# Differential attention on one core: key tiles in five batches instead of six, and no joining addition before the row sums

## The chip, the cores and the metric

One core of a Trainium2 chip runs the whole model block as one program. The metric is the device time of one execution in microseconds (us), as the median of several runs. The change touches one stage of the program, the differential attention; the others are as they were.

## The reference, cut to what matters

The block is a differential attention layer, then a second layer with causal attention, a linear recurrence and feed-forward parts. The stage in question computes this, for 2 images, 8 heads and N = 2304 positions, with two score maps for each head:

```python
attn1 = jax.nn.softmax(jnp.einsum('bhnd,bhmd->bhnm', Q1, K1) * scale, axis=-1)
attn2 = jax.nn.softmax(jnp.einsum('bhnd,bhmd->bhnm', Q2, K2) * scale, axis=-1)
...
out = jnp.einsum('bhnm,bhmd->bhnd', attn1 - lam * attn2, V)
```

Q1, Q2, K1, K2 have 32 columns for each head and V has 64. Both maps need their own row maximum (for a safe exponential) and their own row sum (to divide by).

## The kernel before, in words

**Tiling.** A chunk is 384 queries of one head. There are 16 heads with 6 chunks each, so 96 chunks, and each goes over 18 tiles of 128 keys. Scores lie with the keys on the partitions and the queries in the free dimension, for both maps (j = 0, 1).

**What each engine does for a chunk.**
- TensorE (PE) makes 36 score tiles into a ring of four PSUM banks (`score`, L417), and 30 matmuls into three other banks from which the row maxima of a later chunk are taken (`max_of`, L428; 24 are 512 wide, 6 are 256 wide). It places the negative maxima as an extra row of the queries (`rows`, L436). It multiplies probabilities by values into `out_ps`, map 0 in the left 64 columns of the array and map 1 in the right 64 (`pv_batch`, L453). It adds up the partitions of the row sums with a matmul by ones (`sums`, L463).
- ScalarE (ACT) takes exponentials of the score tiles into the buffers `probs` (L507), places the rows (L514), and takes out the product (L521) and the sums (L528).
- VectorE (DVE) reduces the maxima (L587), adds up 4 of the 18 tiles' probabilities with three additions (`add_up`, L610), inverts the sums (L618) and multiplies the chunk before by them (`normalise`, L626).
- GpSimd (POOL) adds up the other 14 tiles with 13 additions (L661), and then joins its own sum and DVE's in `row_sum` (L667). `NPOOL` is the number of its additions for a chunk, 14.
- SyncE (SP) loads, stores, and sends the row sums through DRAM so that they can be inverted on all partitions.

**Order.** Every engine runs through the same list of batches e of three key tiles, six for a chunk (b = 0 to 5). In step e PE issues the scores of batch e + 1 with five maximum matmuls among them (`scores_and_maxes`), then, at b = 4, the rows of the next chunk, then the products of batch e, then, at b = 1, the sums of the chunk before. DVE reduces the maxima of the step and then, by b, does an addition (after b = 1, 3 and 5), an inversion (b = 2) or the normalising multiplication (b = 4). A maximum matmul waits until DVE has reduced the one three places before it. The `probs` buffers are nine; ScalarE waits for the product and the addition that last read one before it overwrites it. The sums matmul waits for POOL's joining addition:

```python
pe.wait_ge(s_accp, (q + 1) * NPOOL)
```

Of the kernel before, what the change touches and what calls it, by code (L numbers as in the profile page):

```python
# [13 lines left out]
P = 128  # L14
# [224 lines left out]
def differential_attention(nc, qk_hi, qk_lo, v_rows, lambdas, ident, row_sums, row_factors, o_rows):  # L239
# [20 lines left out]
    SCALE = HD ** -0.5  # L260
    on_dve = [g for g in range(STEPS) if g % 4 == 3]
# [3 lines left out]
    TOTAL = CHUNKS * BATCHES  # L265

    def span(q):
# [23 lines left out]
    for e in range(-1, TOTAL):  # L291
        if e + 1 < TOTAL:
            for i in range(BATCH):
                for j in range(2):
                    slot["score", BATCH * (e + 1) + i, j] = len(slot)
        q, b = divmod(e, BATCHES)
        if b == ROWS_AT and 0 <= q < CHUNKS - 1:
            for j in range(2):
                slot["row", q + 1, j] = len(slot)
        if b == SUMS_AT and q > 0:  # L300
            slot["sum", q - 1] = len(slot)
    slot["sum", CHUNKS - 1] = len(slot)

    with ExitStack() as ctx:
# [4 lines left out]
        probs = [sb(f"probs{i}", [P, 2, WIDE]) for i in range(PBUF)]  # L309
        run_pool, row_sum, run_dve, sum_dve = (sb(n, [P, 2, WIDE]) for n in ("run_pool", "row_sum", "run_dve", "sum_dve"))  # L310
        maxes = [sb(f"maxes{i}", [P, 2, WIDE // P, PARTS_OF_KEYS]) for i in range(2)]
        neg_max = [sb(f"neg_max{i}", [P, 2, WIDE // P], F32R) for i in range(NEGS)]
        out_sb = sb("out", [P, WIDE])
        sums_sb = sb("sums", [P, WIDE])
        compact = sb("compact", [P, 2 * WIDE // P])
# [27 lines left out]
        with nc.Block() as block:  # L343
            @block.sync
            def _(sp):
# [17 lines left out]
                def invert_sums(q):  # L363
                    w = span(q)[1]
                    sums_of, factors_of = row_sums[0:2 * w], row_factors[0:2 * w]
                    sp.wait_ge(s_taken, slot["sum", q] + 1)
                    sp.dma_start(sums_of.rearrange("(j n) -> j n", j=2), sums_sb[0:P:VD, 0:w]).then_inc(s_sums, 16)
# [33 lines left out]
            def _(pe):  # L401
                pe.wait_ge(s_ones, 9)
                pe.wait_ge(s_ident, 1)
# [37 lines left out]
                def pv_batch(e):  # L441
                    q, b = divmod(e, BATCHES)
                    n, w = q // PER_HEAD, span(q)[1]
                    if b == 0:
                        if q % PER_HEAD == 0:
                            pe.wait_ge(s_vs, n + 1)
                        if q > 0:
                            pe.wait_ge(s_oev, q)
                    for tile in range(BATCH * e, BATCH * e + BATCH):
                        g = tile % STEPS  # L450
                        pe.wait_ge(s_taken, slot["score", tile, 1] + 1)
                        for j in range(2):
                            mm = pe.matmul(out_ps[VD * j:VD * (j + 1), 0:w], vs[n % 2][:, g, j, :],  # L453
                                           probs[g % PBUF][:, j, 0:w], start=g == 0, stop=g == STEPS - 1,
                                           tile_position=(0, VD * j))
# [37 lines left out]
            def _(act):  # L493
                def exps(tile):
                    q, g = divmod(tile, STEPS)
                    w = span(q)[1]
                    if tile >= PBUF:
                        bq, back = divmod(tile - PBUF, STEPS)
                        act.wait_ge(s_pv, (tile - PBUF) // BATCH + 1)
                        if back in on_pool:  # L500
# [3 lines left out]
                    for j in range(2):  # L504
                        at = slot["score", tile, j]
                        act.wait_ge(s_ring, at + 1)
                        act.activation(probs[g % PBUF][:, j, 0:w], ring[at % BANKS][:, 0:w], ACT.Exp,  # L507
                                       scale=SCALE).then_inc(s_taken, 1)

# [7 lines left out]
                def take_out(q):  # L517
                    act.wait_ge(s_pv, (q + 1) * BATCHES)
                    if q > 0:
                        act.wait_ge(s_norm, q)  # L520
                    act.activation(out_sb[:, 0:span(q)[1]], out_ps[:, 0:span(q)[1]], ACT.Copy).then_inc(s_oev, 1)  # L521

                def take_sums(q):
                    at = slot["sum", q]
                    if q > 0:
                        act.wait_ge(s_sums, q * 16)
                    act.wait_ge(s_ring, at + 1)
                    act.activation(sums_sb[:, 0:span(q)[1]], ring[at % BANKS][:, 0:span(q)[1]], ACT.Copy  # L528
                                   ).then_inc(s_taken, 1)

# [3 lines left out]
                for e in range(-1, TOTAL):  # L534
                    q, b = divmod(e, BATCHES)
                    if e + 1 < TOTAL:
                        for i in range(BATCH):
                            exps(BATCH * (e + 1) + i)
                    if b == ROWS_AT and 0 <= q < CHUNKS - 1:
# [8 lines left out]
            def _(dve):  # L548
# [6 lines left out]
                dve.memset(out_ps[:], 0.0).then_inc(s_ones, 1)  # L555
                dve.memset(out_sb[:], 0.0).then_inc(s_ones, 1)

# [3 lines left out]
                def lambdas_ready():  # L561
# [8 lines left out]
                    step.link(dve.tensor_tensor(lam_diff[:], lam_exp[:, 1, :], lam_exp[:, 0, :], ALU.subtract))  # L570
                    dve.wait_ge(s_ones, 9)
                    for b in range(B):
# [27 lines left out]
                def add_up(q, i):  # L600
# [4 lines left out]
                    if i == ND and q > 0:  # L605

                        dve.wait_ge(s_accp, q * NPOOL)
                    acc = probs[on_dve[0] % PBUF] if i == 1 else run_dve
                    to = sum_dve if i == ND else run_dve
                    dve.tensor_tensor(to[:, :, 0:w], acc[:, :, 0:w], probs[g % PBUF][:, :, 0:w], ALU.add  # L610
                                      ).then_inc(s_accd, 1)
# [8 lines left out]
                def normalise(q):  # L620
# [3 lines left out]
                    if q > 0:  # L624
                        dve.wait_ge(s_st_o, q * 16)
                    dve.tensor_tensor(normed[:, 0:w], out_sb[:, 0:w], recip[:, 0:w], ALU.mult).then_inc(s_norm, 1)  # L626

# [22 lines left out]
            def _(pool):  # L650
                pool.memset(row_sum[:], 1.0).then_inc(s_ones, 1)
# [1555 lines left out]
```

## Time and profile before

| | us |
|---|---|
| median of 3 runs | 5432.79 (5431.19 to 5434.96) |
| profiled execution, its own time | 5433.69 |
| its span in the trace | 5432.0 |
| the stage that the change touches, first to last addition of POOL | 270 to 3099 |

The span is the time from the first to the last instruction in the trace; 1.7 us of the execution's time lie outside it. In the profile a line such as L661 is a line of the kernel file, busy time is that of the engine's own instructions, and "idle before" is how long the engine stood before such an instruction and what ended it.

### The profile page before, as it was taken

To read this page: it belongs to the slowest core of one execution; us is meant where nothing else is said; L and a number is where in the kernel's file an instruction comes from. 1 tells how busy PE (TensorE), PEld (TensorE's weight loads), DVE (VectorE), ACT (ScalarE), POOL (GpSimd) and SP (SyncE) were. 2 spreads that over 40 slices of the span, in tenths; PEclk is the share of its full clock that TensorE was granted. 3 is DMA by queue.
4 is the path that set the end of the run, shared out by engine and by line. 5 is a ranking of instruction groups with operands and counts; after the bars stand their busy time and mean duration, and the time that the engine had idled before them with its cause. 6 is when DMAs were issued, how large, how long until landed. Compare 5 with 4: busy or idle time off the path is not lost. (4 is left out here: it accounts for less than half of the span.)

```text
span 5432.0 us, 66178 instructions
## 1 busy us (share of the span) xinstructions
PE 4963.1 (91%) x22836; PEld 3030.5 (56%) x22836; DVE 3509.2 (65%) x5195; ACT 2424.0 (45%) x5309; POOL 3056.2 (56%) x1603
## 2 busy tenths in 40 slices
PE   8799999999999999999999779699996989888799
PEld 4465555555555555555555334377773555555355
DVE  3478887888878787888788445555553444545484
ACT  3255555555555555555555412144442333333332
POOL 0089999999999999999999711066661000000000
PEclk9899999999999999999999879799998999999899
DMA  6611111111111111111110056522201000000101
GB/s 221 209 42 40 33 32 45 41 32 40 38 45 32 33 40 45 40 33 32 45 41 18 25 155 174 159 56 71 71 14 63 24 16 14 23 17 12 52 7 53
DMA packets 229686, 295.77 MB, mean 54 GB/s; under 512 B 83326, under 2 KB 212870, under 8 KB 221838
## 3 DMA queue, kind: packets, MB, share of 16 engines
q1 hardware_dynamic: 229392, 292.06, 19.4%
q8 instruction: 159, 2.61, 0.2%
q14 instruction: 135, 1.11, 0.1%
HBM read 178.11 MB, written 113.87 MB: 54 GB/s over the span
## 5 line engine op out<-in xcount | busy, mean ns | idle before, releaser
L661 POOL TENSOR_TENSOR diff_run_pool<-diff_run_pool,diff_probs 128x768 f32<-128x768 f32 x1152 | 2233.4, 1939 | 170.9 <-ACT diff_probs L507 6.1
L587 DVE TENSOR_REDUCE diff_maxes<-diff_max 128x1 f32<-128x512 f32 (+1 forms) x2880 | 1627.9, 628 | 541.0 <-PE diff_max L428 540.6
L507 ACT ACTIVATE diff_probs<-diff_ring 128x384 f32<-128x384 f32 x3456 | 1432.9, 496 | 887.3 <-PE diff_ring L417 607.7
L453 PE MATMUL diff_out_ps<-diff_probs,diff_vs 128*64 128x384 f32 x6912 | 1245.3, 496 | 0.0
L428 PE MATMUL diff_max<-diff_ks,diff_qs 96*128 96x512 f32 (+1 forms) x2880 | 1146.2, 400 | 31.0 <-DMA diff_ks<-qk_hi 29.3
L417 PE MATMUL diff_ring<-diff_qs,diff_ks 97*128 97x384 f32 x3456 | 995.9, 343 | 47.8 <-ACT diff_probs L507 46.7
L428 PEld LDWEIGHTS diff_max<-diff_ks,diff_qs 96*128 96x128 f32 x2880 | 547.0, 190 | 397.2 <-issue 369.5
L417 PEld LDWEIGHTS diff_ring<-diff_qs,diff_ks 97*128 97x128 f32 x3456 | 654.3, 190 | 181.1 <-ACT diff_probs L507 85.1
L453 PEld LDWEIGHTS diff_out_ps<-diff_probs,diff_vs 128*64 128x64 f32 x6912 | 445.7, 136 | 513.4 <-issue 288.5
L2044 POOL MEMSET ffn_before<- 128x128 f32 x1 | 0.2, 204 | 988.5 <-POOLq L63 988.5
L1376 POOL TENSOR_TENSOR causal_run_sum<-causal_run_sum,causal_probs 128x768 f32<-128x768 f32 (+2 forms) x208 | 340.6, 1637 | 74.6 <-ACT causal_probs L1250 52.6
L1308 DVE TENSOR_REDUCE causal_maxes<-causal_max 128x2 f32<-128x768 f32 (+2 forms) x252 | 219.9, 873 | 248.0 <-PE causal_max L1183 164.8
L1250 ACT ACTIVATE causal_probs<-causal_ring 128x384 f32<-128x384 f32 (+2 forms) x504 | 206.2, 459 | 193.4 <-PE causal_ring L1161 105.7
L661 POOL TENSOR_TENSOR diff_run_pool<-diff_probs 128x768 f32<-128x768 f32 x96 | 222.8, 2321 | 54.9 <-ACT diff_probs L507 41.2
L610 DVE TENSOR_TENSOR diff_run_dve<-diff_probs 128x768 f32<-128x768 f32 x96 | 234.3, 2441 | 10.5 <-ACT diff_probs L507 10.5
L1182 PE MATMUL causal_max<-causal_ka,causal_qa 128*128 128x384 f32 (+2 forms) x504 | 177.7, 353 | 35.6 <-DVE causal_ident_r L1302 34.4
L982 POOL TENSOR_TENSOR mid_o_in<-mid_o_one,mid_o_two 128x1536 f32<-128x1536 f32 x12 | 41.1, 3428 | 261.2 <-DMA mid_o_two<-o_rows 224.9
L1160 PE MATMUL causal_ring<-causal_qa,causal_ka 128*128 128x384 f32 (+2 forms) x504 | 182.2, 362 | 0.9 <-ACT causal_probs L1250 0.9
L667 POOL TENSOR_TENSOR diff_row_sum<-diff_run_pool,diff_sum_dve 128x768 f32<-128x768 f32 x96 | 174.4, 1817 | 14.3 <-DVE diff_sum_dve L610 1.7
L1719 DVE RECIPROCAL rec_rstd<-rec_std 128x384 f32<-128x384 f32 x36 | 91.9, 2553 | 118.7 <-ACT rec_std L1642 118.7
L1183 PE MATMUL causal_max<-causal_kb,causal_qb 96*128 96x384 f32 (+2 forms) x504 | 165.9, 329 | 0.0
L1207 PE MATMUL causal_out_ps<-causal_probs,causal_vs 128*64 128x384 f32 (+2 forms) x1008 | 165.5, 464 | 0.0
(229 smaller groups left out, 5940.5 us busy)
## 6 DMA issues: line engine op xcount, KB each, us to landing
qk_hi<-proj_hi SPq DMA_DIRECT2D x12, 1536.0 KB, 5.8
qk_lo<-proj_lo SPq DMA_DIRECT2D x12, 1536.0 KB, 9.6
diff_qs<-qk_hi SPq DMA_DIRECT2D x64, 288.0 KB, 4.4
diff_ks<-qk_hi SPq DMA_DIRECT2D x64, 288.0 KB, 6.0
diff_recip<-row_factors SPq DMA_DIRECT2D x192, 96.0 KB, 2.8
o_rows<-diff_normed SPq DMA_DIRECT2D x96, 192.0 KB, 1.9
v_rows<-proj_vst SPq DMA_DIRECT2D x12, 768.0 KB, 7.6
diff_qs<-qk_lo SPq DMA_DIRECT2D x32, 288.0 KB, 5.3
```

The costliest lines, as they stand in the source:

```text
L417: pe.matmul(bank[:, 0:span(q)[1]], ks[par][j][:, g * P:(g + 1) * P], qs[par][j][:, queries(q)], start=True, stop=True).then_inc(s_ring, 1)
L428: pe.matmul(max_ps[u % MAX_BANKS][:, 0:keys.stop - keys.start], qs[n % 2][j][0:ROWS, at:at + P], ks[n % 2][j][0:ROWS, keys], start=True, s ...
L453: mm = pe.matmul(out_ps[VD * j:VD * (j + 1), 0:w], vs[n % 2][:, g, j, :], probs[g % PBUF][:, j, 0:w], start=g == 0, stop=g == STEPS - 1, t ...
L507: act.activation(probs[g % PBUF][:, j, 0:w], ring[at % BANKS][:, 0:w], ACT.Exp, scale=SCALE).then_inc(s_taken, 1)
L587: dve.tensor_reduce(maxes[q % 2][:, j, s:s + 1, h], max_ps[u % MAX_BANKS][:, 0:w], AX.X, ALU.max).then_inc(s_red, 1)
L610: dve.tensor_tensor(to[:, :, 0:w], acc[:, :, 0:w], probs[g % PBUF][:, :, 0:w], ALU.add).then_inc(s_accd, 1)
L661: pool.tensor_tensor(run_pool[:, :, 0:w], acc[:, :, 0:w], probs[g % PBUF][:, :, 0:w], ALU.add).then_inc(s_accp, 1)
L1160: pe.matmul(bank[:, lo:T], ka[turn % 2][j][:, keys], qa[j][:, queries], start=True, stop=False)
L1182: pe.matmul(to[:, j, 0:n], qa[j][:, queries], ka[turn % 2][j][:, keys], start=True, stop=False)
L1250: act.activation(probs[tile % PBUF][:, j, lo:T], ring[at % BANKS][:, lo:T], ACT.Exp, scale=SCALE).then_inc(s_taken, 1)
L1308: dve.tensor_reduce(maxes[z % 2][:, :, s, k], max_ps[u % 2][:, :, 0:n], AX.X, ALU.max).then_inc(s_red, 1)
L1376: pool.tensor_tensor(acc[:, :, lo:T], acc[:, :, lo:T], probs[tile % PBUF][:, :, lo:T], ALU.add).then_inc(s_acc, 1)
```

## The change

Five batches of 4, 4, 4, 3 and 3 key tiles take the place of six of 3, so each step has six maximum matmuls instead of five. Steps are placed anew: DVE's additions come after b = 1, 3 and 4, with the normalising multiplication still after b = 4, the rows at b = 3, the sums still at b = 1. There are twelve `probs` buffers, taken by tile number modulo 12. POOL's joining addition is gone: its last addition writes `sum_pool`, and the sums matmul adds `sum_pool` and `sum_dve` in PSUM. It does so in four column groups of 32 with 192 queries each, where it was two of 64 with 384. The product has two output buffers, so that ScalarE need not wait for the multiplication of the chunk before.

```diff
-    BATCH = 3
-    BATCHES = STEPS // BATCH
+    SIZES = 4, 4, 4, 3, 3
+    BATCHES = len(SIZES)
+    STARTS = [sum(SIZES[:b]) for b in range(BATCHES + 1)]
-    PBUF = 9
+    PBUF = 12
-    SUMS_AT, ROWS_AT, COMPACT_AT, NORMAL_AT = 1, 4, 2, 4
+    SUMS_AT, ROWS_AT, COMPACT_AT, NORMAL_AT = 1, 3, 2, 4
-    ND, NPOOL = len(on_dve) - 1, len(on_pool)
-    add_after = {1: 1, 3: 2, 5: 3}
+    ND, NPOOL = len(on_dve) - 1, len(on_pool) - 1
+    add_after = {1: 1, 3: 2, 4: 3}
...
                 def sums(q):
-                    w = span(q)[1]
+                    w = span(q)[1] // 2
                     bank = free(slot["sum", q])
                     pe.wait_ge(s_accp, (q + 1) * NPOOL)
-                    for j in range(2):
-                        mm = pe.matmul(bank[VD * j:VD * (j + 1), 0:w], ones[:], row_sum[:, j, 0:w],
-                                       start=True, stop=True, tile_position=(0, VD * j))
+                    pe.wait_ge(s_accd, (q + 1) * ND)
+                    for part in (sum_pool, sum_dve):
+                        for j in range(2):
+                            for half in range(2):
+                                row = (2 * j + half) * QUAD
+                                mm = pe.matmul(bank[row:row + QUAD, 0:w], ones[:, 0:QUAD],
+                                               part[:, j, half * w:(half + 1) * w], start=part is sum_pool,
+                                               stop=part is sum_dve, tile_position=(0, row))
                     mm.then_inc(s_ring, 1)
 
                 def scores_and_maxes(e, us):
 
                     us = list(us)
                     if e + 1 < TOTAL:
-                        for i in range(2 * BATCH):
-                            if us and i in (0, 2, 4, 5):
-                                max_of(us.pop(0))
-                            score(BATCH * (e + 1) + i // 2, i % 2)
+                        for i, tile in enumerate(tiles(e + 1)):
+                            for j in range(2):
+                                if us and (j == 0 or i >= 2):
+                                    max_of(us.pop(0))
+                                score(tile, j)
...
                 def take_out(q):
                     act.wait_ge(s_pv, (q + 1) * BATCHES)
-                    if q > 0:
-                        act.wait_ge(s_norm, q)
+                    if q > 1:
+                        act.wait_ge(s_norm, q - 1)
...
-                        acc = probs[on_pool[0] % PBUF] if i == 1 else run_pool
-                        pool.tensor_tensor(run_pool[:, :, 0:w], acc[:, :, 0:w], probs[g % PBUF][:, :, 0:w], ALU.add
+                        if i == NPOOL and q > 0:
+
+                            pool.wait_ge(s_ring, slot["sum", q - 1] + 1)
+                        acc = probs[(q * STEPS + on_pool[0]) % PBUF] if i == 1 else run_pool
+                        to = sum_pool if i == NPOOL else run_pool
+                        pool.tensor_tensor(to[:, :, 0:w], acc[:, :, 0:w], probs[(q * STEPS + g) % PBUF][:, :, 0:w], ALU.add
                                            ).then_inc(s_accp, 1)
-                    pool.wait_ge(s_accd, (q + 1) * ND)
-                    pool.wait_ge(s_accp, (q + 1) * NPOOL - 1)
-                    if q > 0:
-                        pool.wait_ge(s_ring, slot["sum", q - 1] + 1)
-                    pool.tensor_tensor(row_sum[:, :, 0:w], run_pool[:, :, 0:w], sum_dve[:, :, 0:w], ALU.add
-                                       ).then_inc(s_accp, 1)
```

The rest of the diff carries these edits through: the loops of the steps run over `tiles(e)`, ScalarE asks `batch_of(tile)` for the product to wait for, and the store of the sums takes four rows of 192 instead of two of 384.

## Rows read from the trace of the kernel before

**Rows 1.** Windows: one stretch inside the stage; busy us of each engine, then the granted clock.

```profile
500.00:2800.00 2300.00, 2206.16 (x11568) 1339.83 (x11567) 1848.80 (x2828) 1313.22 (x3128) 2143.99 (x1095) 1.00 0.16 38
```

**Rows 2.** Waits of PE and of ACT, 500 to 2800: us in total, times, longest.

```profile
PE diff_ring L463 <- POOL diff_row_sum L667: 51.9, 77, 0.7
PE diff_ring L417 <- ACT diff_probs L507: 41.4, 78, 0.8
...
ACT diff_probs L507 <- POOL diff_run_pool L661: 77.2, 77, 1.3
```

**Rows 3.** POOL's lines: shortest, median, longest ns; first and last start.

```profile
L661 POOL TENSOR_TENSOR diff_run_pool<-diff_probs x96: 1809/2367/2371, 270.1 to 3071.2; 128x768 f32<-128x768 f32 x96
...
L661 POOL TENSOR_TENSOR diff_run_pool<-diff_run_pool,diff_probs x939: 1810/1828/2463, 499.2 to 2797.8; 128x768 f32<-128x768 f32 x188
...
L667 POOL TENSOR_TENSOR diff_row_sum<-diff_run_pool,diff_sum_dve x78: 1804/1811/1820, 509.6 to 2774.9; 128x768 f32<-128x768 f32 x78
```

**Rows 4.** Groups by form, 500 to 2800: busy, mean ns, idle before.

```profile
L661 POOL TENSOR_TENSOR diff_run_pool<-diff_run_pool,diff_probs 128x768 f32<-128x768 f32 x939 | 1819.2, 1937 | 134.6
```

**Rows 5.** Timeline of PE over one chunk: start, us, instructions, idle before.

```profile
1506.68 0.50 PE L428 MATMUL diff_max<-diff_ks,diff_qs 96*128 96x512 f32 x1
...
1511.87 0.87 PE L463 MATMUL diff_ring<-diff_row_sum,diff_ones 128*64 128x384 f32 x4 [0.71 <-POOL diff_row_sum L667]
1512.66 0.50 PE L428 MATMUL diff_max<-diff_ks,diff_qs 96*128 96x512 f32 x1
...
1514.86 0.45 PE L417 MATMUL diff_ring<-diff_qs,diff_ks 97*128 97x384 f32 x1 [0.52 <-ACT diff_probs L507]
...
1517.85 0.50 PE L428 MATMUL diff_max<-diff_ks,diff_qs 96*128 96x512 f32 x1
1518.18 0.52 PE L417 MATMUL diff_ring<-diff_qs,diff_ks 97*128 97x384 f32 x2
1518.54 0.40 PE L428 MATMUL diff_max<-diff_ks,diff_qs 96*128 96x512 f32 x1
1518.77 0.52 PE L417 MATMUL diff_ring<-diff_qs,diff_ks 97*128 97x384 f32 x2
...
1520.16 2.16 PE L453 MATMUL diff_out_ps<-diff_probs,diff_vs 128*64 128x384 f32 x12
1522.25 0.50 PE L428 MATMUL diff_max<-diff_ks,diff_qs 96*128 96x512 f32 x1
...
1527.32 0.50 PE L428 MATMUL diff_max<-diff_ks,diff_qs 96*128 96x512 f32 x1
```

**Rows 6.** Timeline of ACT in the same chunk.

```profile
1518.64 2.44 ACT L507 ACTIVATE diff_probs<-diff_ring 128x384 f32<-128x384 f32 x6 [1.50 <-PE diff_ring L417]
```

**Rows 7.** Timeline of DVE in the same chunk.

```profile
1509.95 2.59 DVE L610 TENSOR_TENSOR diff_run_dve<-diff_probs 128x768 f32<-128x768 f32 x1
...
1516.52 0.18 DVE L618 RECIPROCAL diff_compact_inv<-diff_compact 128x6 f32<-128x6 f32 x1
1518.38 2.82 DVE L587 TENSOR_REDUCE diff_maxes<-diff_max 128x1 f32<-128x512 f32 x5 [1.68 <-PE diff_max L428]
...
1525.55 1.43 DVE L626 TENSOR_TENSOR diff_normed<-diff_out,diff_recip 128x384 f32<-128x384 f32 x1
1527.87 2.81 DVE L587 TENSOR_REDUCE diff_maxes<-diff_max 128x1 f32<-128x512 f32 x5 [0.89 <-PE diff_max L428]
1530.60 0.95 DVE L610 TENSOR_TENSOR diff_sum_dve<-diff_run_dve,diff_probs 128x768 f32<-128x768 f32 x1
```

**Rows 8.** Timelines of POOL and DVE near the stage's end.

```profile
3051.78 2.36 POOL L661 TENSOR_TENSOR diff_run_pool<-diff_run_pool,diff_probs 128x768 f32<-128x768 f32 x1
...
3054.28 1.95 POOL L661 TENSOR_TENSOR diff_run_pool<-diff_run_pool,diff_probs 128x768 f32<-128x768 f32 x1
...
3052.37 2.18 DVE L626 TENSOR_TENSOR diff_normed<-diff_out,diff_recip 128x384 f32<-128x384 f32 x1
3054.47 2.57 DVE L610 TENSOR_TENSOR diff_sum_dve<-diff_run_dve,diff_probs 128x768 f32<-128x768 f32 x1
```

More of the change, by code:

```diff
@@ L257, in differential_attention, with tiles, batch_of @@
     PARTS_OF_KEYS = -(-N // FULL)
-    SUMS_AT, ROWS_AT, COMPACT_AT, NORMAL_AT = 1, 4, 2, 4
+    SUMS_AT, ROWS_AT, COMPACT_AT, NORMAL_AT = 1, 3, 2, 4
     PIECES = (0,), (1,), (2, 3), (4,)
     SCALE = HD ** -0.5
+    QUAD = 32
     on_dve = [g for g in range(STEPS) if g % 4 == 3]
     on_pool = [g for g in range(STEPS) if g not in on_dve]
-    ND, NPOOL = len(on_dve) - 1, len(on_pool)
-    add_after = {1: 1, 3: 2, 5: 3}
+    ND, NPOOL = len(on_dve) - 1, len(on_pool) - 1
+    add_after = {1: 1, 3: 2, 4: 3}
     TOTAL = CHUNKS * BATCHES
+    def tiles(e):
+        q, b = divmod(e, BATCHES)
+        return range(q * STEPS + STARTS[b], q * STEPS + STARTS[b + 1])
+    def batch_of(tile):
+        q, g = divmod(tile, STEPS)
+        return q * BATCHES + max(b for b in range(BATCHES) if STARTS[b] <= g)
     def span(q):
@@ L292, in differential_attention @@
         if e + 1 < TOTAL:
-            for i in range(BATCH):
+            for tile in tiles(e + 1):
                 for j in range(2):
-                    slot["score", BATCH * (e + 1) + i, j] = len(slot)
+                    slot["score", tile, j] = len(slot)
         q, b = divmod(e, BATCHES)
@@ L309, in differential_attention @@
         probs = [sb(f"probs{i}", [P, 2, WIDE]) for i in range(PBUF)]
-        run_pool, row_sum, run_dve, sum_dve = (sb(n, [P, 2, WIDE]) for n in ("run_pool", "row_sum", "run_dve", "sum_dve"))
+        run_pool, sum_pool, run_dve, sum_dve = (sb(n, [P, 2, WIDE]) for n in ("run_pool", "sum_pool", "run_dve", "sum_dve"))
         maxes = [sb(f"maxes{i}", [P, 2, WIDE // P, PARTS_OF_KEYS]) for i in range(2)]
         neg_max = [sb(f"neg_max{i}", [P, 2, WIDE // P], F32R) for i in range(NEGS)]
-        out_sb = sb("out", [P, WIDE])
-        sums_sb = sb("sums", [P, WIDE])
+        out_sb = [sb(f"out{i}", [P, WIDE]) for i in range(2)]
+        sums_sb = sb("sums", [P, WIDE // 2])
         compact = sb("compact", [P, 2 * WIDE // P])
@@ L366, in invert_sums @@
                     sp.wait_ge(s_taken, slot["sum", q] + 1)
-                    sp.dma_start(sums_of.rearrange("(j n) -> j n", j=2), sums_sb[0:P:VD, 0:w]).then_inc(s_sums, 16)
+                    sp.dma_start(sums_of.rearrange("(r n) -> r n", r=P // QUAD), sums_sb[0:P:QUAD, 0:w // 2]
+                                 ).then_inc(s_sums, 16)
                     sp.wait_ge(s_sums, (q + 1) * 16)
@@ L401, in _ @@
             def _(pe):
-                pe.wait_ge(s_ones, 9)
+                pe.wait_ge(s_ones, 8)
                 pe.wait_ge(s_ident, 1)
@@ L448, in pv_batch @@
                             pe.wait_ge(s_oev, q)
-                    for tile in range(BATCH * e, BATCH * e + BATCH):
+                    for tile in tiles(e):
                         g = tile % STEPS
@@ L453, in pv_batch @@
                             mm = pe.matmul(out_ps[VD * j:VD * (j + 1), 0:w], vs[n % 2][:, g, j, :],
-                                           probs[g % PBUF][:, j, 0:w], start=g == 0, stop=g == STEPS - 1,
+                                           probs[tile % PBUF][:, j, 0:w], start=g == 0, stop=g == STEPS - 1,
                                            tile_position=(0, VD * j))
@@ L498, in exps @@
                         bq, back = divmod(tile - PBUF, STEPS)
-                        act.wait_ge(s_pv, (tile - PBUF) // BATCH + 1)
+                        act.wait_ge(s_pv, batch_of(tile - PBUF) + 1)
                         if back in on_pool:
@@ L506, in exps @@
                         act.wait_ge(s_ring, at + 1)
-                        act.activation(probs[g % PBUF][:, j, 0:w], ring[at % BANKS][:, 0:w], ACT.Exp,
+                        act.activation(probs[tile % PBUF][:, j, 0:w], ring[at % BANKS][:, 0:w], ACT.Exp,
                                        scale=SCALE).then_inc(s_taken, 1)
@@ L518, in take_out @@
                     act.wait_ge(s_pv, (q + 1) * BATCHES)
-                    if q > 0:
-                        act.wait_ge(s_norm, q)
-                    act.activation(out_sb[:, 0:span(q)[1]], out_ps[:, 0:span(q)[1]], ACT.Copy).then_inc(s_oev, 1)
+                    if q > 1:
+                        act.wait_ge(s_norm, q - 1)
+                    act.activation(out_sb[q % 2][:, 0:span(q)[1]], out_ps[:, 0:span(q)[1]], ACT.Copy).then_inc(s_oev, 1)
                 def take_sums(q):
@@ L527, in take_sums @@
                     act.wait_ge(s_ring, at + 1)
-                    act.activation(sums_sb[:, 0:span(q)[1]], ring[at % BANKS][:, 0:span(q)[1]], ACT.Copy
-                                   ).then_inc(s_taken, 1)
+                    w = span(q)[1] // 2
+                    act.activation(sums_sb[:, 0:w], ring[at % BANKS][:, 0:w], ACT.Copy).then_inc(s_taken, 1)
                 act.wait_ge(s_lam, 2)
@@ L536, in _ @@
                     if e + 1 < TOTAL:
-                        for i in range(BATCH):
-                            exps(BATCH * (e + 1) + i)
+                        for tile in tiles(e + 1):
+                            exps(tile)
                     if b == ROWS_AT and 0 <= q < CHUNKS - 1:
@@ L555, in _ @@
                 dve.memset(out_ps[:], 0.0).then_inc(s_ones, 1)
-                dve.memset(out_sb[:], 0.0).then_inc(s_ones, 1)
+                dve.memset(out_sb[0][:], 0.0).then_inc(s_ones, 1)
                 dve.wait_ge(s_const, 16)
@@ L570, in lambdas_ready @@
                     step.link(dve.tensor_tensor(lam_diff[:], lam_exp[:, 1, :], lam_exp[:, 0, :], ALU.subtract))
-                    dve.wait_ge(s_ones, 9)
+                    dve.wait_ge(s_ones, 8)
                     for b in range(B):
@@ L605, in add_up @@
                     if i == ND and q > 0:
-                        dve.wait_ge(s_accp, q * NPOOL)
-                    acc = probs[on_dve[0] % PBUF] if i == 1 else run_dve
+                        dve.wait_ge(s_ring, slot["sum", q - 1] + 1)
+                    acc = probs[(q * STEPS + on_dve[0]) % PBUF] if i == 1 else run_dve
                     to = sum_dve if i == ND else run_dve
-                    dve.tensor_tensor(to[:, :, 0:w], acc[:, :, 0:w], probs[g % PBUF][:, :, 0:w], ALU.add
+                    dve.tensor_tensor(to[:, :, 0:w], acc[:, :, 0:w], probs[(q * STEPS + g) % PBUF][:, :, 0:w], ALU.add
                                       ).then_inc(s_accd, 1)
@@ L625, in normalise @@
                         dve.wait_ge(s_st_o, q * 16)
-                    dve.tensor_tensor(normed[:, 0:w], out_sb[:, 0:w], recip[:, 0:w], ALU.mult).then_inc(s_norm, 1)
+                    dve.tensor_tensor(normed[:, 0:w], out_sb[q % 2][:, 0:w], recip[:, 0:w], ALU.mult).then_inc(s_norm, 1)
                 for u in range(FIRST_MAXES):
@@ L650, in _ @@
             def _(pool):
-                pool.memset(row_sum[:], 1.0).then_inc(s_ones, 1)
                 for q in range(CHUNKS):
```

## The prediction

> **What bounds the kernel now.** I read the windows first, then the waits, then the lines of POOL, then one chunk of the timeline on each engine, where each view asks the next one a question. In the windows [rows 1] the stage runs at a granted clock of 1.00, PE is busy 96% and POOL 93% of the time: two candidates. The waits [rows 2] decide: PE stands twice in each chunk (51.9 and 41.4 us over 77 and 78 chunks), once for POOL's joining addition and once for an exponential, and that exponential itself waits for POOL to give back a buffer. POOL, on its lines, waits for nobody. From the first and last start of L667, (2774.9 - 509.6) / 77 = 29.42 us is a chunk [rows 3]; and POOL's own work gives just that: 12 x 1.937 + 2.367 + 1.811 + 14 gaps of 134.6 / 939 = 0.143 is 29.42 [rows 3, 4]. So POOL, back to back, sets the pace, and PE's two waits are its shadow. The timeline [rows 5] prices that shadow: a plain step on PE, from one first maximum to the next, is 1522.25 - 1517.85 = 4.40. Step b = 1 lasts 1512.66 - 1506.68 = 5.98, of which 0.79 is the sums matmul (1512.66 - 1511.87), so 0.79 is waiting (0.71 of it is shown as idle). The step after it lasts 5.19, so 0.79 more than plain. The rows step lasts 1527.32 - 1522.25 = 5.07, so 0.67 more. PE alone would need 6 x 4.40 + 0.79 + 0.67 = 27.86.
>
> **POOL.** Without the joining addition, 1.811 + 0.143 go: its floor is 27.47. Both of PE's waits then go, 0.79 + 0.79 = 1.58 a chunk, the second also because with twelve buffers an exponential overwrites a tile three places older. Whether the gain stays depends on PE's and DVE's new steps.
>
> **PE's steps.** Marginal costs from [rows 5]: score to score or to maximum about 0.18, maximum to score 0.23, first maximum to score 0.33, products 0.645 a tile ((2.16 - 0.87) / 4 for each two of the twelve matmuls that run side by side, twice) plus 0.155 for the change from scores and back (1522.25 - 1520.16 = 2.09 for three tiles). A plain step's scores and maxima take 2.31 (1520.16 - 1517.85) for six scores and five maxima. A step with eight scores and six maxima takes 2.31 + 2 x 0.18 + 0.23 + 0.06 = 2.96, as it ends on a 384 wide score and not on a 256 wide maximum; one with six scores and six maxima takes about 2.5. Steps score the next batch and multiply their own: b = 0: 2.96 + 2.73 = 5.69; b = 1: 5.69 + 0.79 of sums = 6.48; b = 2: 2.51 + 2.73 = 5.24; b = 3: 2.81 + 0.67 + 2.09 = 5.57, with the rows, and with some 0.2 behind a maximum bank that DVE has not reduced; b = 4: 2.96 + 2.09 = 5.05. The sum is 28.03. So five batches save PE nothing (+0.17 against 27.86): one turn less is paid back by 256 wide maxima that no longer lie under the turn.
>
> The sums matmul: as many columns pass as before if four groups run at once (two operands x 192 columns in place of one x 384, in two passes each), so 0.79. No row here shows four groups at once; the nearest is this matmul's own, where two groups of 64 share the array. If only two run at once, its 0.64 of streaming doubles, +0.64. I take 0.79, since the row of the sums is one of groups that run side by side, and keep both ends.
> The Trainium skill (TensorEngine Tiling (Array Packing), Key Properties) says that changing the tiling mode drains the engine. The row that bears on it is the 0.155 beside the streaming of the products, and it agrees. By that rule the sums add one more such change to a chunk, 15 us over the stage as an estimate, and the forecast would be 5438; the sum goes without it.
>
> **DVE, the new wait.** Two of its operations read two SBUF tensors and so meet POOL: in [rows 8] the multiplication asks at 3052.37, POOL's addition ends at 3054.14, and the multiplication ends 0.41 later; POOL's next then ends 1.68 after it; only then does DVE's addition, asked for at 3054.47, run: it ends at 3057.04, 0.81 after POOL's end. So they exclude each other, and POOL, already waiting, goes in between two DVE operations. Before, the multiplication (b = 4) and the last addition (b = 5) lie in different steps and DVE is back in time: it reduces the next first maximum 0.55 after PE issued it (1527.32, 1527.87 [rows 5, 7]). After, both lie in b = 4, PE's shortest step. Counting from that step's first maximum: first reduction at 0.53, a 512 wide one each 0.60, a 256 wide one 0.33 [rows 7], so five and one are issued by 3.86. Then DVE waits w for POOL, 0.81 addition, 1.68 POOL, 0.41 multiplication, less 0.08 of overlap at issue: free at 6.68 + w. The next step's first maximum is ready at 5.05 + 0.53 = 5.58: DVE is 1.10 + w late. PE then stands at that step's fourth and fifth maximum, whose banks the late reductions free: about 0.89 + w.
>
> What is w? POOL's first addition of a chunk follows the fourth exponential of that same step. Exponentials start 0.79 after the first maximum (1518.64 - 1517.85) and take 0.41 each [rows 6], so it starts near 2.5 and ends at 4.31; DVE asks at 3.86: w = 0.45. PE stands 1.34 in each chunk. Between ends: nothing, if DVE keeps the port for both (then it is free at 3.86 + 0.45 + 1.14 = 5.45); 2.7, if DVE asks just after POOL's second addition began (w = 1.8). I take 1.34, because it is how [rows 8] went.
>
> **Edits at no cost.** DVE's other additions: the one of b = 1 took 2.59 [rows 7]; 3.86 + 2.59 = 6.45 ends before 6.48 + 0.53. The inversion came 3.86 after the sums step (1516.52 - 1512.66) and DVE has reductions until 3.86. Take-out of sums, half as wide, and the second output buffer lie on ACT, busy 57% [rows 1]. The store of four rows of 192 moves the same bytes, and SP issues as many. The rows at b = 3 still come one step after the maxima are done. Without this cover each would show as a wait of ACT or PE at L417.
>
> **Sum.** A chunk: 28.03 + 1.34 = 29.37 against 29.42, so -0.05 x 95, about -5. Ends of the stage, an estimate: the last joining addition, 1.95, goes from the end; and POOL's first interval, (3071.2 - 270.1) - 94 x 29.42 = 35.6 [rows 3], shrinks by some 3, as no backlog of POOL builds up. Total -10: on the profiled execution's 5433.7 (span 5432.0 and 1.7 around it; 0.9 above the median) that is 5423.
>
> **Rivals.**
> (a) *DVE is not late*: it holds the port for both operations, or the maxima cover it. PE's 28.03 sets the pace: 5423 - 1.34 x 94 = 5297. For it: POOL has 1.9 us to spare in each chunk and might stand idle just there. Against: [rows 8], and that POOL's second addition has its data at about 3.3, before DVE asks. 0.15.
> (b) *The four groups of 32 don't share the array*: 0.64 x 96 more: 5484, slower. Decides once the sums step costs over 0.9 instead of 0.79. For it: no row shows four groups. 0.17.
> (c) *DVE asks too late*: more than 0.6 after 3.86, POOL's second addition is under way and w is near 1.8: 5423 + 1.35 x 94 = 5550. 0.08.
> (d) *POOL stays the bound*, its floor raised by waits for DVE: it would need 1.9 us more than 27.47: about 5430. 0.05.
> Forecast as above: 0.55.
>
> **Numbers.** A difference under 0.2% (10.9 us) can hardly be told from none. The forecast sums five steps to about 0.25 each way a chunk, so its own range is 5398 to 5448: faster 0.26, same 0.17, slower 0.12. With (a) faster 0.41; with (d) same 0.21; with (b) and (c) slower 0.38. The range goes from 5280, below (a), to 5500, above (b), and leaves out (c) and the edges of (a) and (b), under 0.2.
>
> **What would show it.** Right: POOL idle before its first addition of each chunk; no wait at the sums matmul; PE standing about 1.3 us a chunk at L428 for DVE's L587; DVE's addition and multiplication adjacent, together over 3 us; the sums matmul near 0.8. Wrong: no wait at L428 (a), a sums matmul of 1.3 or more (b), a wait of 2.5 or more (c), POOL back to back (d).

## The result, and the profile after

The changed kernel takes 5477.44 us (median of 4 runs, 5474.31 to 5479.34) against 5433.88 of the kernel before (4 runs, 5431.19 to 5438.72): a ratio of 1.0079, 95% interval 1.0061 to 1.0096. It is slower, by 44 us or 0.8%. The forecast was 5423, faster; the time lies inside the range that was given, on the other side of no change. The profiled execution took 5474.31, with a span of 5472.6.

All rows of after are read as those of before. First the windows of the same stretch, then waits in it (us in total, times, longest), to set beside [rows 1, 2]:

```profile
500.00:2800.00 2300.00, 2215.97 (x12267) 1317.28 (x12267) 1862.27 (x2776) 1245.27 (x3069) 1958.02 (x998) 0.99 0.16 37
```

```profile
POOL diff_run_pool L683 <- ACT diff_probs L526: 229.2, 219, 2.9
...
PEld diff_max L441 <- DVE diff_maxes L606: 187.4, 382, 1.3
...
PE diff_max L441 <- DVE diff_maxes L606: 77.5, 90, 1.1
```

POOL is busy 85% of this stretch instead of 93% and stands for exponentials 3.0 us in a chunk (229.2 / 77). It has ceased to set the pace. Both of PE's old waits [rows 2] are gone. In their place PE waits for DVE's reductions of the maxima, on its matmuls and on its weight loads. The granted clock of the stretch is 0.99, where it was 1.00.

The sums matmul (shortest, median, longest ns; first and last start) gives the period. It comes in 76 chunks of the stretch (608 instructions, 8 to a chunk and operand):

```profile
L480 PE MATMUL diff_ring<-diff_sum_pool,diff_ones x608: 326/338/350, 527.2 to 2775.8; 128*32 128x192 f32 x152
```

A chunk lasts (2775.8 - 527.2) / 75 = 29.98 us, against 29.42 before [rows 3]. Over some 95 chunks that is 53 us more. The profiled executions differ by 40.6, so the ends of the stage give some 12 back.

Where a chunk's time goes is seen on PE. The timeline of PE (start, us, instructions, idle before), from the first maximum of one b = 0 to that of the next, and on into the next chunk; it answers to [rows 5]:

```profile
1470.69 0.50 PE L441 MATMUL diff_max<-diff_ks,diff_qs 96*128 96x512 f32 x1
...
1473.45 0.50 PE L441 MATMUL diff_max<-diff_ks,diff_qs 96*128 96x512 f32 x1 [0.98 <-DVE diff_maxes L606]
...
1477.79 0.50 PE L441 MATMUL diff_max<-diff_ks,diff_qs 96*128 96x512 f32 x1
...
1484.27 0.39 PE L441 MATMUL diff_max<-diff_ks,diff_qs 96*128 96x256 f32 x1
...
1489.67 0.50 PE L441 MATMUL diff_max<-diff_ks,diff_qs 96*128 96x512 f32 x1
...
1495.28 0.50 PE L441 MATMUL diff_max<-diff_ks,diff_qs 96*128 96x512 f32 x1
...
1500.46 0.50 PE L441 MATMUL diff_max<-diff_ks,diff_qs 96*128 96x512 f32 x1
...
1503.20 0.50 PE L441 MATMUL diff_max<-diff_ks,diff_qs 96*128 96x512 f32 x1 [0.96 <-DVE diff_maxes L606]
...
1504.82 4.50 PE L466 MATMUL diff_out_ps<-diff_probs,diff_vs 128*64 128x384 f32 x16
1509.24 0.50 PE L441 MATMUL diff_max<-diff_ks,diff_qs 96*128 96x512 f32 x1
...
1512.20 2.80 PE L466 MATMUL diff_out_ps<-diff_probs,diff_vs 128*64 128x384 f32 x16
1514.93 0.53 PE L480 MATMUL diff_ring<-diff_sum_pool,diff_ones 128*32 128x192 f32 x8
1515.28 0.51 PE L480 MATMUL diff_ring<-diff_sum_dve,diff_ones 128*32 128x192 f32 x8
1515.72 0.39 PE L441 MATMUL diff_max<-diff_ks,diff_qs 96*128 96x256 f32 x1
...
1518.39 2.80 PE L466 MATMUL diff_out_ps<-diff_probs,diff_vs 128*64 128x384 f32 x16
1521.12 0.50 PE L441 MATMUL diff_max<-diff_ks,diff_qs 96*128 96x512 f32 x1
```

Three things are to be seen. The first chunk's steps last 7.10, 6.48, 5.40, 5.61 and 5.18, together 29.77; PE stands in b = 0 ahead of its fourth maximum. The sums take 1515.72 - 1514.93 = 0.79, with both operands and four groups. And in the second chunk the sixteen product matmuls behind the stand take 4.50 us where the next sixteen take 2.80: b = 0 lasts 1509.24 - 1500.46 = 8.78 instead of 7.10. The windows of these two stretches show why (the column behind POOL's is the granted clock):

```profile
1504.80:1509.20 4.40, 4.40 (x17) 1.57 (x16) 1.07 (x2) 0.67 (x2) 3.19 (x2) 0.61 0.00 0
1509.20:1514.00 4.80, 4.80 (x28) 3.19 (x28) 4.18 (x7) 3.17 (x8) 2.87 (x2) 1.00 0.00 0
```

The clock falls to the lower of its two levels, 1.2 GHz, for most of these products, though PE is busy all the time there. It does so in 11 of 95 chunks of the stage, which then last 31.3 to 31.6 us; before, it did so in none of the stage between 310 and 2990 us. So the period of 29.98 is 29.77 and 11 x 1.7 / 95 = 0.20 for the clock.

DVE and POOL between b = 4 and the next b = 0, in the chunk that follows (answering to [rows 7, 8]):

```profile
1526.83 0.50 PE L441 MATMUL diff_max<-diff_ks,diff_qs 96*128 96x512 f32 x1
...
1532.01 0.50 PE L441 MATMUL diff_max<-diff_ks,diff_qs 96*128 96x512 f32 x1
```

```profile
1527.37 3.41 DVE L606 TENSOR_REDUCE diff_maxes<-diff_max 128x1 f32<-128x512 f32 x6 [1.05 <-PE diff_max L441]
1530.70 1.29 DVE L629 TENSOR_TENSOR diff_sum_dve<-diff_run_dve,diff_probs 128x768 f32<-128x768 f32 x1
1531.92 2.19 DVE L645 TENSOR_TENSOR diff_normed<-diff_out,diff_recip 128x384 f32<-128x384 f32 x1
```

```profile
1529.34 1.83 POOL L683 TENSOR_TENSOR diff_run_pool<-diff_probs 128x768 f32<-128x768 f32 x1 [1.33 <-ACT diff_probs L526]
1531.32 2.37 POOL L683 TENSOR_TENSOR diff_run_pool<-diff_run_pool,diff_probs 128x768 f32<-128x768 f32 x1
```

POOL's first addition starts 2.51 after the step's first maximum, DVE's addition 3.87 after it, POOL's second goes in between DVE's two operations, and DVE is free at 1534.11, 2.1 after the next step's first maximum was issued. This is the new wait that the prediction described, to about 0.1 us.

### The profile page after: what moved, and what is told of

Same layout as the page of the kernel before. It is cut to its first block and busy times, and to the rows that moved or that the text cites. A ratio compares the mean times of both kernels' runs of the same rounds, so it can differ in the third digit from the quotient of the medians.

```text
span 5472.6 us, 68285 instructions
## 1 busy us (share of the span) xinstructions
PE 5015.7 (92%) x23988; PEld 3029.1 (55%) x23988; DVE 3571.5 (65%) x5195; ACT 2374.0 (43%) x5309; POOL 2873.5 (53%) x1506
## 5 line engine op out<-in xcount | busy, mean ns | idle before, releaser
L683 POOL TENSOR_TENSOR diff_run_pool<-diff_run_pool,diff_probs 128x768 f32<-128x768 f32 x1056 | 2047.4, 1939 | 293.0 <-ACT diff_probs L526 164.7
L526 ACT ACTIVATE diff_probs<-diff_ring 128x384 f32<-128x384 f32 x3456 | 1397.0, 509 | 924.0 <-PE diff_ring L430 916.5
L441 PE MATMUL diff_max<-diff_ks,diff_qs 96*128 96x512 f32 (+1 forms) x2880 | 1180.5, 413 | 130.9 <-DVE diff_maxes L606 93.4
L430 PE MATMUL diff_ring<-diff_qs,diff_ks 97*128 97x384 f32 x3456 | 1017.9, 344 | 1.2 <-ACT diff_qs L533 0.4
L466 PEld LDWEIGHTS diff_out_ps<-diff_probs,diff_vs 128*64 128x64 f32 x6912 | 459.1, 138 | 565.5 <-issue 400.8
L430 PEld LDWEIGHTS diff_ring<-diff_qs,diff_ks 97*128 97x128 f32 x3456 | 641.0, 190 | 97.7 <-ACT diff_probs L526 20.1
L683 POOL TENSOR_TENSOR diff_run_pool<-diff_probs 128x768 f32<-128x768 f32 x96 | 175.1, 1824 | 390.3 <-ACT diff_probs L526 390.2
L683 POOL TENSOR_TENSOR diff_sum_pool<-diff_run_pool,diff_probs 128x768 f32<-128x768 f32 x96 | 225.8, 2352 | 13.3 <-issue 0.8
L645 DVE TENSOR_TENSOR diff_normed<-diff_out,diff_recip 128x384 f32<-128x384 f32 x96 | 207.1, 2157 | 6.8 <-DMA diff_recip<-row_factors 6.8
```

The source lines that it names most:

```text
L430: pe.matmul(bank[:, 0:span(q)[1]], ks[par][j][:, g * P:(g + 1) * P], qs[par][j][:, queries(q)], start=True, stop=True).then_inc(s_ring, 1)
L441: pe.matmul(max_ps[u % MAX_BANKS][:, 0:keys.stop - keys.start], qs[n % 2][j][0:ROWS, at:at + P], ks[n % 2][j][0:ROWS, keys], start=True, s ...
L526: act.activation(probs[tile % PBUF][:, j, 0:w], ring[at % BANKS][:, 0:w], ACT.Exp, scale=SCALE).then_inc(s_taken, 1)
L645: dve.tensor_tensor(normed[:, 0:w], out_sb[q % 2][:, 0:w], recip[:, 0:w], ALU.mult).then_inc(s_norm, 1)
L683: pool.tensor_tensor(to[:, :, 0:w], acc[:, :, 0:w], probs[(q * STEPS + g) % PBUF][:, :, 0:w], ALU.add).then_inc(s_accp, 1)
```

## The experiments

Ten kernels were run, each an edit of the changed kernel. Ratios are to the kernel before, with 95% intervals.

| kernel | us | ratio | chunk, us |
|---|---|---|---|
| after | 5477.44 | 1.0079 (1.0061 to 1.0096) | 29.98 |
| e1 multiplication moved | 5329.71 | 0.9811 (0.9795 to 0.9828) | 28.38 |
| e2 six batches | 5336.30 | 0.9827 (0.9811 to 0.9843) | 28.44 |
| e3 six batches, nine buffers | 5337.34 | 0.9827 (0.9810 to 0.9843) | 28.47 |
| e4 joining addition kept | 5441.03 | 1.0016 (1.0007 to 1.0026) | 29.47 |
| e5 addition moved | 5330.75 | 0.9808 (0.9792 to 0.9825) | 28.35 |
| e6 both moved | 5642.07 | 1.0386 (1.0369 to 1.0404) | 31.76 |
| e7 e1, shorter reductions | 5294.48 | 0.9746 (0.9730 to 0.9763) | 28.07 |
| e8 e1, sums in two groups | 5386.38 | 0.9915 (0.9898 to 0.9932) | 28.93 |
| e9 e1, maxima spread by tiles | 5321.26 | 0.9802 (0.9784 to 0.9819) | 28.27 |
| e10 e4 and e1 together | 5451.57 | 1.0038 (1.0023 to 1.0053) | 29.59 |

Chunks are the mean from the first and last sums matmul or last addition of POOL in the stretch from 500 to 2800 us; for e10 over the whole stage.

### e1: DVE's two operations apart

The multiplication moves to b = 0 of the chunk after, so that it no longer follows the last addition.

```diff
-    SUMS_AT, ROWS_AT, COMPACT_AT, NORMAL_AT = 1, 3, 2, 4
+    SUMS_AT, ROWS_AT, COMPACT_AT, NORMAL_AT = 1, 3, 2, 0
...
-                    if b == NORMAL_AT and q > 0:
-                        normalise(q - 1)
+                    if b == NORMAL_AT and q > 1:
+                        normalise(q - 2)
...
```

> The changed kernel, with the normalising multiplication moved one step on, to b = 0 of the chunk after. Theory (DVE's last addition and the multiplication lie together in the shortest step, POOL's addition goes between them, and PE stands for the late reductions in b = 0): the stand at the maximum matmuls of b = 0, about 1.3 us a chunk, goes; so do the falls of the clock that follow it; a chunk takes the unstalled steps 5.69 + 6.48 + 5.40 + 5.71 + 5.18 = 28.46 and the run about 5477 - (29.96 - 28.46) x 94 = 5336. Rival (six maxima a step on three banks are what costs): the stand stays, spread over the steps, and the run stays over 5440. Rival (the sums in four groups of 32 cost): no change.

5329.71 us, 148 less than after. Its windows, its wait of PE for DVE, and DVE around b = 4 and b = 0:

```profile
500.00:2800.00 2300.00, 2290.89 (x12968) 1390.85 (x12965) 1864.18 (x2931) 1297.20 (x3241) 2080.98 (x1054) 1.00 0.17 40
```

```profile
PE diff_max L441 <- DVE diff_maxes L606: 1.9, 8, 0.5
```

```profile
1500.03 3.41 DVE L606 TENSOR_REDUCE diff_maxes<-diff_max 128x1 f32<-128x512 f32 x6 [0.56 <-PE diff_max L441]
1503.36 2.15 DVE L645 TENSOR_TENSOR diff_normed<-diff_out,diff_recip 128x384 f32<-128x384 f32 x1
1505.70 3.54 DVE L606 TENSOR_REDUCE diff_maxes<-diff_max 128x1 f32<-128x512 f32 x6 [0.20 <-PE diff_max L441]
...
1526.52 1.28 DVE L629 TENSOR_TENSOR diff_sum_dve<-diff_run_dve,diff_probs 128x768 f32<-128x768 f32 x1
```

The stand is gone (77.5 us to 1.9), PE is busy 99.6%, and the clock is 1.00 with no fall in the stage. The multiplication still takes 2.15, since it still waits for POOL; but alone in its step it costs PE nothing, as DVE still waits 0.20 for the next maximum. PE's steps are now 5.67, 6.47, 5.40, 5.62 and 5.18: 28.34. They are those of after but for b = 0, so the stand was 29.77 - 28.34 = 1.43.

### e5 and e6: the other one moved, and both

In e5 the last addition moves to b = 0 of the next chunk and the multiplication stays; e6 is e1 and e5 together.

```diff
-    add_after = {1: 1, 3: 2, 4: 3}
+    add_after = {1: 1, 3: 2}
...
+                    if b == 0 and q > 0:
+                        add_up(q - 1, ND)
...
```

> The changed kernel, with DVE's last addition of a chunk moved to b = 0 of the chunk after, and the normalising multiplication left at b = 4: the pair is parted the other way round. Theory (two operations that meet POOL in one step are what costs): as the run with the multiplication moved, 28.35 us a chunk, 5325 to 5345. Rival (the multiplication in the shortest step costs by itself): the stand stays, 5430 or more.

> Both the last addition and the multiplication moved to b = 0, so the pair stays together but lies in a step of 5.69 us in place of 5.05. Theory: DVE is free at 3.86 + w + 2.82 and the next maximum ready at 5.69 + 0.53, so it is late by 0.46 + w, and PE stands 0.2 + w in each chunk; with w between 0 and 1 a chunk takes 28.6 to 29.6: 5355 to 5450, likeliest 5400. Rival (the length of the step doesn't matter): 5477. Rival (any move out of b = 4 cures it): 5330.

e5 takes 5330.75, as e1. So neither operation is the costly one; having both in one step is. e6 puts them together again, in b = 0, and is the slowest of all, 5642.07, by far more than expected. DVE and PE of e6:

```profile
1512.50 2.50 DVE L629 TENSOR_TENSOR diff_sum_dve<-diff_run_dve,diff_probs 128x768 f32<-128x768 f32 x1
1514.92 2.18 DVE L645 TENSOR_TENSOR diff_normed<-diff_out,diff_recip 128x384 f32<-128x384 f32 x1
1517.03 3.75 DVE L606 TENSOR_REDUCE diff_maxes<-diff_max 128x1 f32<-128x512 f32 x6
```

```profile
1517.76 0.80 PE L441 MATMUL diff_max<-diff_ks,diff_qs 96*128 96x512 f32 x1 [1.66 <-DVE diff_maxes L606]
1520.30 4.83 PE L466 MATMUL diff_out_ps<-diff_probs,diff_vs 128*64 128x384 f32 x16
```

The addition lasts 2.50, of which 0.81 is its own [rows 8]: it asked some 1.7 us too early for POOL's end, far from the at most 1 that the expectation allowed. That is the case that rival (c) priced, at another place. A chunk without a fall of the clock lasts 30.34, so 2.00 more than in e1: the expectation's own 0.2 + w gives 1.9 for w = 1.7, so that its sum held and its bound on w did not. The clock falls in 58 of the 95 chunks of the stage, which then last 31.8 or 33.4. The rest of e6's loss over e1 is this clock.

### e2 and e3: six batches again, with twelve and nine buffers

The joining addition stays away, the batches are again six of 3, and the last addition and the multiplication fall in different steps, as before the change.

```diff
-    SIZES = 4, 4, 4, 3, 3
+    SIZES = 3, 3, 3, 3, 3, 3
-    SUMS_AT, ROWS_AT, COMPACT_AT, NORMAL_AT = 1, 3, 2, 4
+    SUMS_AT, ROWS_AT, COMPACT_AT, NORMAL_AT = 1, 4, 2, 4
-    add_after = {1: 1, 3: 2, 4: 3}
+    add_after = {1: 1, 3: 2, 5: 3}
```

e3 has `PBUF = 9` besides.

> The changed kernel with six batches of three tiles and the steps placed as in the kernel before (twelve buffers and no joining addition kept). Theory (the five batches and their placing cost, the rest gains): DVE's addition and multiplication lie in different steps again, PE has no wait but its own 27.86 a chunk, POOL's floor is 27.47; about 5477 - (29.96 - 27.9) x 94 = 5283. Rival (giving up the joining addition is worth nothing, or the sums matmul in four groups costs it): between 5420 and 5440, as before.

> As the run with six batches, with nine buffers for the probabilities in place of twelve. Theory (the wait of ACT for a buffer was POOL being the bound): with POOL's floor at 27.47 under PE's 27.86 there is little waiting for a buffer, at most 0.3 us a chunk: 5283 to 5315. Rival (the twelve buffers carry the gain): the wait of ACT for POOL and PE's 0.5 idle behind it stay, about 0.8 us a chunk: 5360 or more.

5336.30 and 5337.34. So without the five batches and their placing, the rest of the change (no joining addition on POOL, both operands in the sums matmul, a second output buffer) makes the kernel 1.7% faster, the twelve buffers have no part in it, and the new batches with their placing took the gain away again. The second output buffer was not tried alone. Five batches with DVE's pair apart (e1) and six (e2) differ by 7 us, and their intervals overlap, so the five batches by themselves bring nothing clear. Both runs lie above their expectations; e2 stays 53 us above the 5283. DVE and PE of e2 at b = 5:

```profile
1522.78 2.31 DVE L629 TENSOR_TENSOR diff_sum_dve<-diff_run_dve,diff_probs 128x768 f32<-128x768 f32 x1
1525.01 2.80 DVE L606 TENSOR_REDUCE diff_maxes<-diff_max 128x1 f32<-128x512 f32 x5
```

```profile
1519.51 0.50 PE L441 MATMUL diff_max<-diff_ks,diff_qs 96*128 96x512 f32 x1
...
1523.90 0.50 PE L441 MATMUL diff_max<-diff_ks,diff_qs 96*128 96x512 f32 x1
...
1528.74 0.50 PE L441 MATMUL diff_max<-diff_ks,diff_qs 96*128 96x512 f32 x1
```

The addition waits 1.5 us for POOL (2.31 against 0.81), DVE comes to the next maxima 1.1 after they were issued, and the step of PE that begins there, b = 0, is 4.84 instead of 4.39. A single operation of this kind can thus be late too: in chunks of the stretch in which the addition takes 1.88, that step lasts 4.40. In the mean b = 0 lasts 4.73, which is 0.33 of the 0.58 a chunk that was missing. The rest lies in b = 3 and b = 4 (4.57 and 5.16 in the mean, for 4.40 and 5.07); its cause stays open.

### e8: do four groups share the array?

e1, with the sums of both operands in two groups of 64 with 384 columns, as the kernel before had them for its one. ScalarE then takes out 384 columns for 192, and SyncE stores two rows for four.

```diff
-                            for half in range(2):
-                                row = (2 * j + half) * QUAD
-                                mm = pe.matmul(bank[row:row + QUAD, 0:w], ones[:, 0:QUAD],
-                                               part[:, j, half * w:(half + 1) * w], start=part is sum_pool,
-                                               stop=part is sum_dve, tile_position=(0, row))
+                            mm = pe.matmul(bank[VD * j:VD * (j + 1), 0:w], ones[:],
+                                           part[:, j, 0:w], start=part is sum_pool,
+                                           stop=part is sum_dve, tile_position=(0, VD * j))
```

> The run with the multiplication moved, with the sums in two column groups of 64 and 384 queries for both operands, in place of four of 32 and 192. Theory (the sums matmul lies on PE's path, and four groups run side by side): 0.65 us more in each chunk, 5330 + 62 = 5392. Rival (something else sets the pace and the sums are covered): 5330 to 5345.

5386.38, 57 us above e1. On PE the step with the sums, b = 1, lasts 6.98 in place of 6.48, so 0.50 a chunk, for the forecast's 0.64. With two groups twice the columns pass; with four, 0.79 holds both operands. Rival (b) falls, though its time (5484) was the nearest to the result; that was luck. The Trainium skill (TensorEngine Tiling (Array Packing), Key Properties) says that changing the tiling mode drains the engine. The rows of after show no further cost of it here, where the prediction named 15 us as an estimate: from the products of four tiles to the sums PE takes 1514.93 - 1512.20 = 2.73, and from the next such products to a maximum the same (1521.12 - 1518.39).

### e4 and e10: the joining addition kept with five batches

POOL's joining addition is back, DVE's last addition waits for it before it overwrites its own sum, and the sums take one operand, still in four groups. e10 has e1's edit besides.

```diff
-    ND, NPOOL = len(on_dve) - 1, len(on_pool) - 1
+    ND, NPOOL = len(on_dve) - 1, len(on_pool)
...
-                    for part in (sum_pool, sum_dve):
+                    for part in (sum_pool,):
...
+                    pool.wait_ge(s_accd, (q + 1) * ND)
...
+                    pool.tensor_tensor(sum_pool[:, :, 0:w], run_pool[:, :, 0:w], sum_dve[:, :, 0:w], ALU.add
+                                       ).then_inc(s_accp, 1)
```

> The changed kernel with the joining addition kept on POOL (the sums matmul then takes its one result, in four groups of 32). Theory (in the changed kernel DVE's lateness, not POOL, sets the pace, but POOL's floor with the addition is 29.42, close under it): a chunk takes 29.8 to 30.3, as POOL's rest before its first addition goes and DVE meets it later; 5465 to 5515. Rival (giving up the addition is what keeps the changed kernel from being slower still): 1.9 us a chunk more, 5650.

> The run with the joining addition kept on POOL, with the multiplication moved one step on as well. Theory (POOL's floor with the addition is 29.42, and binds once the stand is gone): 29.4 a chunk, 5425 to 5440, so nothing is gained by moving the multiplication alone. Rival (POOL is not the bound with five batches): about 28.0, 5300.

Both miss. e4 is 36 us faster than after: with this arrangement the addition given up cost time instead of saving it. The joining addition in e4 and in e10 (first and last start):

```profile
L684 POOL TENSOR_TENSOR diff_sum_pool<-diff_run_pool,diff_sum_dve x78: 1814/1959/2094, 511.4 to 2780.6; 128x768 f32<-128x768 f32 x78
```

```profile
L685 POOL TENSOR_TENSOR diff_sum_pool<-diff_run_pool,diff_sum_dve x96: 1801/2342/2622, 304.6 to 3115.3; 128x768 f32<-128x768 f32 x96
```

e4's chunk is (2780.6 - 511.4) / 77 = 29.47, the floor of POOL that the prediction gave (29.42). e10's is (3115.3 - 304.6) / 95 = 29.59, of the same size, although DVE's pair is apart. In the stretch POOL waits 14 us in all in e4 and 7 in e10, where it waited 229 for exponentials alone in after; and in e10 PE waits 48 us for the joining addition at the sums. So with the addition POOL is the bound either way, and moving the multiplication brings nothing (5451.57, at 16 falls of the clock between 310 and 2990 us, against 10 in e4). Only both together bring the gain: without the addition 148 us by the move, with it none.

### e7 and e9: what the steps of PE hold beside their matmuls

e7 is e1 with every reduction over 7/8 of its bank; it leaves an eighth of the keys out of the row maximum. e9 is e1 with 6, 7, 5, 5 and 7 maxima in the five steps instead of six in each, fewer in the steps that wait.

```diff
-                    w = keys_of(h).stop - keys_of(h).start
+                    w = (keys_of(h).stop - keys_of(h).start) * 7 // 8
```

```diff
-        max_from.append(min(max_from[-1] + PER_BATCH, len(max_work)))
+        max_from.append(min(max_from[-1] + (6, 7, 5, 5, 7)[e % BATCHES], len(max_work)))
```

> The run with the multiplication moved, with DVE's reductions of the maxima over the first seven eighths of each bank (leaves out an eighth of the keys from the row maximum; nothing else changes, PE's matmuls are as wide as before). Theory (28.34 a chunk in place of the 27.86 of six batches without waits, and of the 28.03 less 0.2 forecast, is PE waiting for the three maximum banks in b = 2, 3 and 4, 0.13 to 0.2 each): the waits go, about 27.85 a chunk, 5280 to 5295. Rival (PE's own steps are that long, no bank is late): 5330.

> The run with the multiplication moved, with the maxima shared out by the step's score tiles: 6, 7, 5, 5 and 7 for b = 0 to 4, in place of six in each. Theory (steps that score three tiles have too many maxima for three banks): b = 2 and b = 3 lose their 0.16 and 0.1 to 0.2, b = 1 and b = 4 gain a maximum each that may wait up to 0.1; about 28.0 to 28.2 a chunk, 5300 to 5317. Rival (a seventh maximum in a step waits as long as the two that are taken out): 5330 or more.

The weight loads of the maxima waiting for DVE, in e1 and in e7 (81 and 82 chunks):

```profile
PEld diff_max L441 <- DVE diff_maxes L606: 75.3, 247, 0.8
```

```profile
PEld diff_max L441 <- DVE diff_maxes L606: 44.7, 164, 0.3
```

PE of e7, from the first maximum of b = 2 to that of the next b = 0:

```profile
1517.87 0.38 PE L441 MATMUL diff_max<-diff_ks,diff_qs 96*128 96x256 f32 x1
...
1523.17 0.50 PE L441 MATMUL diff_max<-diff_ks,diff_qs 96*128 96x512 f32 x1
...
1528.71 0.50 PE L441 MATMUL diff_max<-diff_ks,diff_qs 96*128 96x512 f32 x1
...
1533.79 0.50 PE L441 MATMUL diff_max<-diff_ks,diff_qs 96*128 96x512 f32 x1
```

e7's chunk is 28.07, by 0.31 shorter than e1's in the mean and 0.28 in the median (28.06 against 28.34), at the same matmuls. The 0.28 lies in three steps: in the median b = 2, 3 and 4 last 5.31, 5.53 and 5.08 in place of 5.40, 5.62 and 5.17, so 0.09 less each. So at least that much of e1's steps is PE waiting behind the three banks of the maxima. The time lies in the range expected, but the chunk does not come down to 27.85: the waits became shorter and did not all go. In b = 2 and b = 3 of e7 the sixth maximum still starts 0.05 us after the end of the reduction that frees its bank, as in e1.

e9 gets a little back by order alone and misses its range by 4 us: b = 2 and b = 3 last 5.04 and 5.14 in the mean, but b = 1 and b = 4 grow to 6.77 and 5.60. Its 5321.26 is the lowest time here of a kernel that computes the whole reference, though its interval overlaps e1's.

## Why the prediction was wrong

**What held.** That POOL would no longer be the bound, that both of PE's waits would go, that the sums would cost 0.79, that POOL would go in between DVE's addition and multiplication, that w would be 0.45 (the forecast had DVE's addition 3.86 and POOL's first 2.5 after the first maximum; they came 3.87 and 2.51 after it), and that PE would stand in b = 0. The stand was 1.43 for 1.34. e1, e5 and e6 show that the pair, and not either operation, is the cause. Of the rivals, (a) fails by the stand, (b) by the sums and e8, (c) by w, (d) by POOL's idle time.

**The step that failed** is the sum of PE's steps, 28.03. Measured, with the same terms: b = 0 5.67 for 5.69, b = 1 6.48 for 6.48, b = 2 5.40 for 5.24, b = 3 5.61 for 5.57, b = 4 5.18 for 5.05, together 28.34 (b = 0 as in e1). The working counted matmuls and allowed for a wait behind an unreduced bank, some 0.2, in b = 3 alone. But PE comes to a bank before DVE has left it in b = 2 and b = 4 as well. Without its 0.2 the count is 27.83, and so 0.51 was waiting or was counted short: e7 shows 0.28 of it to be this wait, 0.09 in each of the three steps. Whether the other 0.23 is wait that e7 still holds, or matmuls that take longer than counted, stays open; that e7's 28.06 comes so near 28.03 proves nothing, as 28.03 held a wait. With 0.09 of the stand, a chunk without a fall of the clock is 29.77 instead of 29.37: 0.40 x 95 = 38 us.

**What was not in it** is the clock: 11 chunks at 1.7 each, 19 us. The prediction took a stand as the time in which PE waits, and no more. 5423 + 38 + 19 = 5480, against 5474.31 of the profiled execution; the ends of the stage were some 6 better than estimated.

**Why it moved the other way.** The forecast gain was the difference of two nearly equal periods, 29.37 and 29.42, and so hung on tenths: its own range of 0.25 a chunk took in neither the 0.40 nor the clock. The gain that was looked for exists: 96 us in e2 and 103 in e1. It went into a new wait, made by moving an addition into the step of the multiplication, as e1 and e5 show by undoing either half.

**Open.** Why the clock falls in 11 chunks and not in the 84 others, which hold the same stand. What the 0.23 of PE's steps is that e7 leaves. Which part of e10's 11 us over e4 is its clock.

## What to carry to other kernels

When an engine is relieved of work and another becomes the bound, sum the new bound's steps with their short waits (here three buffers behind a reducing engine), not its instructions alone; and when the forecast gain is smaller than that sum's uncertainty, say that the sign is open. Two operations that wait for the same other engine should lie in different steps: alone in its step each waited up to 1.7 us here, of which PE felt nothing in e1 and 0.33 a chunk in e2, and both in one step cost 148 us in 5477. Of a change with several parts, try the parts alone: here one was worth 96 us and the other took back more than that.

## What the runs showed that was not expected

A short stand of TensorE can cost more than itself. With PE busy over 99% (e1, e2, e3, e5, e7, e9), the clock did not fall in the stage before its end; in e8, as busy, it fell once, behind a single stand of 1.55. Before the change PE stood 0.71 and 0.52 in each chunk, and it did not fall either. With a stand of 1.43 in each chunk it fell to 1.2 GHz in 11 chunks of 95, and with one of some 2.0 (e6) in 58, each time in the products of four tiles behind the stand; in e6 often in the matmuls just ahead of them too. The windows of e6 over the stretch show it as a granted clock of 0.95:

```profile
500.00:2800.00 2300.00, 2174.06 (x11594) 1290.97 (x11595) 1752.10 (x2622) 1179.68 (x2895) 1846.82 (x943) 0.95 0.15 36
```

Four column groups of 32 and 192 fp32 columns each, two operands after each other, took 0.79 us with the change to and from them; two groups of 64 with 384 made the step 0.50 longer.
